# First feed-forward product in four 32-row strips in a windowed-attention and linear-attention block

**Profiler page.** The page is one execution under the profiler, slowest core; times in us unless marked ns, Lnnn a source line. Parts: engine busy times, 40 slices in busy tenths (PEclk is TensorE's granted clock), DMA queues, the critical chain, the costliest instruction groups (busy, mean ns, idle before and its releaser), DMA issues.

```text
span 7749.6 us, 147710 instructions
## 1 busy us (share of the span) xinstructions
PE 6952.8 (90%) x53876; PEld 3829.8 (49%) x53876; DVE 4854.1 (63%) x9455; ACT 3714.7 (48%) x6721; POOL 414.4 (5%) x164
## 2 busy tenths in 40 slices
PE   7998899998899998999988998889998899988897
PEld 4445555455454554544555544545455454544552
DVE  4666666656666666666666666666666666666665
ACT  4554444544445544455444454444554445544442
POOL 0000000000000000000000000000000000000000
PEclk9999999999999999999999999999999999999998
DMA  1000000000000000000000000000000000000000
GB/s 44 8 12 12 12 6 8 12 12 12 10 3 12 12 12 12 6 8 12 12 12 6 7 12 12 12 11 2 12 12 12 12 6 8 12 12 12 4 8 11
DMA packets 68401, 82.76 MB, mean 11 GB/s; under 512 B 13504, under 2 KB 66752, under 8 KB 67008
## 3 DMA queue, kind: packets, MB, share of 16 engines
q1 hardware_dynamic: 67520, 71.38, 3.5%
HBM read 19.94 MB, written 12.85 MB: 4 GB/s over the span
## 4 chain that ended last, share of the span: by engine, by line
PE 74%; DVE 13%; issue 6%; ACT 4%; SPq 1%; DMA 1%; DVEq 0%; ACTq 0%
PE lbank L587 40%; PE wbank L587 27%; PE wbank L697 5%; DVE lrs L1177 1%; DVE mx L1135 1%; SPq L563 1%; DMA xsb<-lxparts 1%; DVE qf L1234 1%; ACT qs L935 1%; PE wbank L725 1%; ACT lrs L972 1%; DVE qf L1224 1%; PE wbank L617 1%; ACT rs L928 0%; DVE vbd L1125 0%
## 5 line engine op out<-in xcount | busy, mean ns | idle before, releaser
L945 ACT ACTIVATE pts<-wbank 98x452 f32<-98x452 f32 x1024 | 556.7, 544 | 992.4 <-PE wbank L697 992.1
L587 PE MATMUL wbank<-kbd,qs 128*49 128x196 f32 x8192 | 931.8, 344 | 47.7 <-DVE pr L1137 47.7
L977 ACT ACTIVATE ex<-lbank,cst 112x512 f32<-112x512 f32 x896 | 586.6, 684 | 603.5 <-PE lbank L587 599.7
L1210 DVE SCALAR_TENSOR_TENSOR kf<-ex,lbank 112x512 f32<-112x512 f32 x896 | 592.0, 685 | 414.7 <-ACT ex L977 407.6
L1234 DVE TENSOR_TENSOR qf<-qf,lbank 128x392 f32<-128x392 f32 x1024 | 535.0, 558 | 444.7 <-PE lbank L587 435.6
L1135 DVE TENSOR_REDUCE mx<-wbank 113x8 f32<-113x392 f32 x1024 | 575.5, 562 | 289.4 <-PE wbank L587 262.9
L1026 POOL TENSOR_TENSOR kbd<-ks,cst 128x1568 f32<-128x1568 f32 x128 | 361.7, 2837 | 7053.8 <-DVE ks L1118 7053.8
L587 PEld LDWEIGHTS wbank<-kbd,qs 128*49 128x49 f32 x8192 | 488.1, 125 | 455.5 <-issue 260.4
L942 ACT ACTIVATE pr<-pr 113x392 f32<-113x392 f32 x1024 | 538.8, 526 | 350.4 <-DVE pr L1137 333.6
L984 ACT ACTIVATE ex<-lbank,cst 128x392 f32<-128x392 f32 x1024 | 552.2, 586 | 296.4 <-PE lbank L587 296.4
L1224 DVE SCALAR_TENSOR_TENSOR qf<-ex,lbank 128x392 f32<-128x392 f32 x1024 | 535.2, 559 | 227.3 <-ACT ex L984 227.3
(11 more groups left out here) (157 smaller groups left out, 10030.4 us busy)
## 6 DMA issues: line engine op xcount, KB each, us to landing
xsa<-lxparts SPq DMA_DIRECT2D x512, 49.0 KB, 1.9
xin<-x_dram SPq DMA_DIRECT2D x32, 392.0 KB, 3.9
xsb<-lxparts SPq DMA_DIRECT2D x256, 49.0 KB, 1.9
out_dram<-yo SPq DMA_DIRECT2D x32, 392.0 KB, 3.1
qf<-weights_dram SPq DMA_DIRECT2D x1, 1600.0 KB, 11.8
qf<-consts_dram SPq DMA_DIRECT2D x1, 1536.0 KB, 17.8
cst<-consts_dram SPq DMA_DIRECT2D x1, 1434.0 KB, 14.6
wts<-weights_dram SPq DMA_DIRECT2D x1, 1130.0 KB, 7.5
```

Source lines behind the costliest of these rows:

```text
L587: return nc.tensor.matmul(dst, lhsT, rhs, start=start, stop=stop)
L945: nc.scalar.activation(pts[:, u % 2, :, :], bank[0:2 * WTOK, :].rearrange("p (k q) -> p k q", k=4)[:, :, 0:PAIRQ], ACT.Copy)\
L977: nc.scalar.activation(ex[0:TILE, s[1] % 3, :], bank[0:TILE, :], ACT.Exp, bias=C("minus1", TILE)).then_inc(e_ready, 1)
L1210: V.scalar_tensor_tensor(out=kf[:, k % 4, :], in0=ex[0:TILE, k % 3, :], scalar=1.0, in1=lbank[lplace[("zk", k)][0]][0:TILE, :], op0=ALU.mi ...
```

**Timings so far.**

- measured, median of 3: 7748.77 us (7747.23 to 7760.32)
- span of the profiled execution: 7749.6 us
- TensorE matmul busy: 6952.8 us (90%), 53876 instructions
- TensorE weight load busy: 3829.8 us (49%)
- VectorE busy: 4854.1 us (63%)
- ScalarE busy: 3714.7 us (48%)
- GpSimd busy: 414.4 us (5%)
- chain that ended last: PE 74%, DVE 13%, issue 6%, ACT 4%
- mean granted TensorE clock: 0.976

**Task.**

```python
def ffn(x, w1, b1, w2, b2):                      # w1: 32 x 128, w2: 128 x 32
    return jax.nn.gelu(x @ w1 + b1, approximate=False) @ w2 + b2
...
inpt = x
h = layer_norm(x, g2, be2)
x = ffn(h, fw1, fb1, fw2, fb2) + inpt            # block 0
...
inpt = x
h = layer_norm(x, g4, be4)
x = ffn(h, fw3, fb3, fw4, fb4) + inpt            # block 1
```

**Patch.** Each of the four products of the hidden step now takes only the 32 rows of its own group from the weights and from the normalised tokens; the 96 rows that it leaves out are zeros in the weights. The banks, the columns, the order of instructions, the waits and the number of matmuls stay as they are.

```diff
                     for g in range(GROUPS):
                         bank = w_claim(pe, n, ("h", t, j, g))
-                        mm(bank[:, 0:HALF], W(f"w1{t}")[:, g * HID:(g + 1) * HID], xh[:, j, 0:HALF]).then_inc(w_fill(("h", t, j, g)), 1)
+                        rows = slice(32 * g, 32 * g + 32)
+                        mm(bank[:, 0:HALF], W(f"w1{t}")[rows, g * HID:(g + 1) * HID], xh[rows, j, 0:HALF]).then_inc(w_fill(("h", t, j, g)), 1)
```

**Forecast.** TensorE, busy 90% of the span and carrying 74% of the chain of waits, was taken as the bound; gains of 0, 1.8, 0.1 and 0.5 us sum to 2.4 us an image, 77 us for 32, hence 7672 us (7635 to 7735).

**Outcome.** The edit hardly moved the run time (+0.47%).

The changed kernel took 7792.07 us (median of 6, 7781.11 to 7807.06) against 7755.62 us for the kernel before (median of 6): ratio 1.0047, 95% interval 1.0034 to 1.0060. It is slower by about half a per cent where 1% faster was forecast. The profiled execution's span is 7782.0 us against 7749.6 us.

The account below looks back on a forecast made before the run.

Parts of the forecast that it names:

- Four row strips overlap as four column strips do: All four hidden steps: row strips with own banks overlap, so each takes about 1.0 us instead of 2.90, about 1.85 less.
- Block 0, half 1, 1.8 us an image: First block's second hidden step: the next group is ready, so everything behind moves up, gaining 1.8 us an image.
- Block 1, 0.1 and 0.5 us by the Gelus: Second block: the second product waits for ScalarE's Gelus; 0.1 us gained in half 0, 0.5 us in half 1.
- Block 0, half 0, nothing is gained: First block's first hidden step: TensorE already idles 1.32 us behind it for VectorE's split of the reciprocals, so no gain.
- The clock may take back a few tenths of a microsecond an image: Behind the loop's end, granted clock 0.50: less TensorE work ahead may bring an earlier fall or later recovery, costing tenths.
- The rival named in the prediction: Hidden steps: strips do not overlap, each step stays 2.9 us; about 7760 us. No chance of its own; within 0.2%: 0.10.
- the cost of switching shapes: Part of the non-overlap rival: the switch of shape adds some 0.1 us to each of four hidden steps.

**Why the prediction was wrong.**

**The main cause.** TensorE's clock. An image's pass through the loop (an iteration, some 239 us) spent 21.0 us at 1.2 GHz instead of 9.9 us, and that took back more than the strips gave. The plainest place is the hidden step of block 0, half 0. It became shorter where nothing stood ready behind it: TensorE was busy for 1.86 us instead of 2.83 us and then waited 1.97 us for VectorE instead of 1.32 us. Behind that wait the granted clock was 0.51 (1.2 GHz) where it had been 1.00 (2.4 GHz), and the unchanged matmuls there took 1.49 and 1.54 us instead of 0.84 and 0.88. This happened in 27 of 30 iterations, and in none before. With each product of that one step made twice, which brings the wait back to 1.32 us and adds nothing but work, the kernel took 7672.09 us, 0.9886 of the kernel before, against 1.0047 for the changed kernel: two profiled spans of 7674.1 and 7782.0 us, at the same 230 us an iteration at full clock. It has 8.1 us less low clock (time at 1.2 GHz) in an iteration than the changed kernel, of the 11.1 us that the change had added; 3.6 us of it lie right behind that step. With the strips in that step alone the kernel was slower too, 1.0069.

**Four row strips overlap as four column strips do, about 1.0 us for the step: right for half 1 of each block, too low for half 0.** In half 1 the step took 0.94 us instead of 2.90 and 2.87. In half 0 the third and fourth products started only when VectorE had finished with a bank, so only two strips overlapped at a time: 2.08 us instead of 2.83 in block 0, a wait of 0.22 us included, and 1.58 instead of 2.80 in block 1. The Trainium skill, in "TensorE: Matmul & The Clock Gate", section "Part 3: Packing small matmuls — row/col tiling", says that slices which begin at partitions 0, 32, 64 and 96 run at the same time, and gives 3.07 times for four strips with 512 columns; the trace agrees in half 1, with 2.90 / 0.94 = 3.1 for 392 columns.

**Block 0, half 1, 1.8 us an image: right.** The strips in this half alone gave 0.9904 of the time before, and 1.7 us an iteration with the low clock reckoned out (0.47 us for each us of it).

**Block 1, 0.1 and 0.5 us by the Gelus: right for the Gelus, too small for the block.** The Gelus went from 2.08 to 2.02 us and from 2.56 to 2.02 us. With the strips in block 1 alone, an iteration was 1.2 us shorter at full clock, not 0.6, and yet the kernel was only 0.15% faster, because 2.4 us more of low clock took most of it.

**Block 0, half 0, nothing is gained because TensorE already idles behind it: this is the step that failed.** It is true that the next start is set by VectorE; the step took "no gain" for "no effect". The wait grew from 1.32 to 1.97 us, and behind it came 4.4 us of low clock an iteration where there had been none. With the strips in this step alone an iteration took 240.7 us instead of 238.6.

**The clock may take back a few tenths of a microsecond an image, around the loop's end: mis-sized and in the wrong place.** An iteration has 21.0 us of low clock instead of 9.9, which takes 4.8 us, not a few tenths, at the 0.46 to 0.49 us that each us of it cost. Of the 11.1 us more, 4.4 lie at that hidden step, 3.9 (7.5 against 3.6) some 190 to 215 us into the iteration behind a wait of TensorE for VectorE's gates that itself has not changed (78.1 us in all against 78.2), and most of the rest around the loop's end. At full clock the change gives 3.8 us an iteration, more than the 2.4 us of the forecast: over 30 iterations some 114 us of gain were there, give or take 15 us, and the clock took some 145 us.

**The rival named in the prediction, strips that do not overlap, and the cost of switching shapes: wrong.** With every product made four times over in strips, the clock was 0.979 in the mean, so the form costs no clock. That kernel was slower all the same, 1.0094 of the time before, and 3.1 of the 3.5 us that an iteration was longer at full clock lie in block 1, where the Gelus of half 1 had to wait about 2 us longer for their banks.

On the clock, the Trainium skill, "TensorE: Matmul & The Clock Gate", section "HAM oscillation — how this bites in real kernels", says that a loop in which short runs of matmuls alternate with waits can fall back to the lower clock each time around. In the page's case the waits are for DMA and last some 3 to 5 us. This trace agrees in kind, with low clock behind the same wait in 27 of 30 iterations (0.51 in the stretch read), but here the wait was only 1.97 us.

**Open.** Why the stretch of low clock behind the wait for the gates became longer, though that wait did not, and why the low clock of the parts doesn't add up to that of the whole. Every change moves the later waits in time as well as their length, and no run here separates the two. Nor does any run say whether the longer wait (1.97 us against 1.32) or the shorter work ahead of it (1.86 us against 2.83) lowers the clock, as making the products twice puts back both, to 1.32 us behind 2.51 us of work.

**What to carry to other kernels.**

Before shortening a TensorE step, look at what it waits for next: if the step only ends earlier into a wait, the change can cost time through the clock of the work behind it. Make the step fast where work is ready (here half 1 of block 0, 0.9904) and leave it long, or pad it, where none is, so long as the padding delays no reader of its banks: made twice, the step gave 0.9886 in all, made four times 1.0052, with Gelus that started later and a longer DMA wait. A kernel with full rows in that one step and strips in the other three was not run. Read the granted clock in windows right behind each changed step, not only the mean of the span.

**What the runs showed of the hardware that was not expected.**

- A difference of 0.65 us in one wait (1.97 against 1.32 us), with 1.0 us less work ahead of it (1.86 against 2.83 us), separated 2.4 from 1.2 GHz for what followed, in 27 of 30 iterations against none.
- Eight passes more on the busiest engine in each image made the kernel 1.4% faster (7782.0 to 7674.1 us of span).
- One us of low clock cost 0.46 to 0.49 us of an iteration in three kernels (before, changed, products of one step made twice), close to the half that an engine that is always the limit would lose. The same line through the other kernels gives 0.40 to 0.50, and through the one with every product made four times 0.35, so the price is not the same everywhere.
- Four 32-row products overlap only as far as their banks are free: 0.94 us for all four at once, 1.58 us for two pairs, 2.08 us where the second pair waited 0.22 us for its banks.
